# Three 3x3 convolutions read 96 partitions of column-shifted copies, one batch per column tile, in place of nine block-diagonal taps

## The edit

The zero-bordered tile becomes XR: 96 partitions (column shift x channel) by batch, 34 rows and 32 columns. The map is written into it three times with a column shift of -1, 0 and 1. VectorE writes the two shifted copies and ScalarE the middle one, per batch and in two parts of rows (17, then 15). The convolution contracts over the 96 partitions, one matmul per row tap and batch, with a 96x32 weight and its output in the batch's own 32 partitions of the bank: 12 matmuls of 512 columns per half in place of 9. XNB is now filled by VectorE, from the map before normalisation, where ScalarE copied it. Layer 2 takes its extremes from the raw map and scales them afterwards. GpSimd's border memset covers XR (96 x 4352 elements) in place of XNP (128 x 1156). Weights are loaded in nine DMAs, not three.

```diff
-        XNP = sb("XNP", [P, WP, WP])
-        XN = XNP[:, 1:H + 1, 1:W + 1]
+        XR = sb("XR", [KC, B, H + 2, W])
+        SHIFTS = ((1, W, 0), (0, W, 0), (0, W - 1, 1))
+        XN = YR[:, :].rearrange("p (a b) -> p a b", a=H)
-        CONVW = [sb(f"CONVW{n}", [P, TAPS, P]) for n in range(3)]
+        CONVW = [sb(f"CONVW{n}", [KC, K, C]) for n in range(3)]
...
-            nc.gpsimd.memset(XNP[:, :, :], 0.0).then_inc(border_zero, 1)
+            nc.gpsimd.memset(XR[:, :, :, :], 0.0).then_inc(border_zero, 1)
...
+            def shifted_copies(n, map):
+                act.wait_ge(gn_scale, n)
+                act.wait_ge(border_zero, 1)
+                for h in range(2):
+                    src_rows = slice(0, 17) if h == 0 else slice(17, H)
+                    dst_rows = slice(1 + src_rows.start, 1 + src_rows.stop)
+                    for b in range(B):
+                        part = slice(b * C, (b + 1) * C)
+                        ins = nc.scalar.activation(
+                            XR[C:2 * C, b, dst_rows, :], map[part, :].rearrange("p (a b) -> p a b", a=H)[:, src_rows, :],
+                            ACT.Identity, bias=SHIFT[part, :], scale=RSTD[part, :])
+                    ins.then_inc(copy_act, 1)
...
-                act.wait_ge(xnb_zero, 1)
-                act.wait_ge(gn_done, n + 1)
-                for b in range(B):
-                    part = slice(b * C, (b + 1) * C)
-                    nc.scalar.copy(XNB[part, :, b * W:(b + 1) * W], XN[part, :, :]).then_inc(s["xnb_ready"], 1)
-
+                shifted_copies(n, X)
...
+                nc.vector.scalar_tensor_tensor(SHIFT[:, :], MV[:, 0:1], -1.0, RSTD[:, :], ALU.mult,
+                                               ALU.mult).then_inc(gn_scale, 1)
+                dve.wait_ge(border_zero, 1)
+                for h in range(2):
+                    src_rows = slice(0, 17) if h == 0 else slice(17, H)
+                    dst_rows = slice(1 + src_rows.start, 1 + src_rows.stop)
+                    for b in range(B):
+                        part = slice(b * C, (b + 1) * C)
+                        for kx in (0, 2):
+                            x0, x1, sx = SHIFTS[kx]
+                            ins = nc.vector.tensor_scalar(
+                                XR[kx * C:(kx + 1) * C, b, dst_rows, x0:x1], maps[part, src_rows, sx:sx + x1 - x0],
+                                MV[part, 0:1], RSTD[part, :], ALU.subtract, ALU.mult)
+                    ins.then_inc(copy_dve, 1)
+                if n != 2:
+                    dve.wait_ge(xnb_zero, 1)
+                    for b in range(B):
+                        part = slice(b * C, (b + 1) * C)
+                        nc.vector.tensor_scalar(XNB[part, :, b * W:(b + 1) * W], maps[part, :, :], MV[part, 0:1],
+                                                RSTD[part, :], ALU.subtract, ALU.mult
+                                                ).then_inc(S1["xnb_ready"] if n == 1 else S3["xnb_ready"], 1)
...
-            link(nc.vector.tensor_reduce(RMAX[:, 0:1], XN, AX.XY, ALU.max))
-            link(nc.vector.tensor_reduce(RMAX[:, 1:2], XN, AX.XY, ALU.min))
+            nc.vector.tensor_reduce(RMAX[:, 0:1], RES[:, :], AX.X, ALU.max)
+            link(nc.vector.tensor_reduce(RMAX[:, 1:2], RES[:, :], AX.X, ALU.min))
+            link(nc.vector.tensor_scalar(RMAX[:, :], RMAX[:, :], MV[:, 0:1], RSTD[:, :], ALU.subtract, ALU.mult))
...
                 for j in halves:
-                    for t in range(TAPS):
-                        ky, kx = t // K, t % K
-                        ins = nc.tensor.matmul(D_BANK[j][:, :].rearrange("p (a b) -> p a b", a=16), CONVW[n][:, t, :],
-                                               XNP[:, 16 * j + ky:16 * j + ky + 16, kx:kx + W],
-                                               start=(t == 0), stop=(t == TAPS - 1))
-                        if midway and t == TAPS // 2:
+                    pe.wait_ge(copy_dve, 2 * n + j + 1)
+                    pe.wait_ge(copy_act, 2 * n + j + 1)
+                    for ky in range(K):
+                        for b in range(B):
+                            ins = nc.tensor.matmul(
+                                D_BANK[j][b * C:(b + 1) * C, :].rearrange("p (a b) -> p a b", a=16), CONVW[n][:, ky, :],
+                                XR[:, b, 16 * j + ky:16 * j + ky + 16, :], start=(ky == 0), stop=(ky == K - 1))
+                        if midway and ky == 1:
                             midway()
                     ins.then_inc(done, 1)
```

More of the change, by code:

```diff
@@ L38 @@
 PXPAD = B * HW + SPX
-WP = W + 2
+KC = K * C
 VC = HALVES * TAPS * 16
@@ L209, in build @@
         RSTD = sb("RSTD", [P, 1])
+        SHIFT = sb("SHIFT", [P, 1])
         POOLED = sb("POOLED", [P, 1])
@@ L231, in build @@
         gn_done = sem("gn_done")
+        gn_scale, copy_dve, copy_act = sem("gn_scale"), sem("copy_dve"), sem("copy_act")
         ft0_zero = sem("ft0_zero")
@@ L307, in _ @@
             for n in range(3):
-                sp.dma_start(CONVW[n][:, :, :], A[f"convw{n}"]).then_inc(ld_w1, 16)
+                for x in range(K):
+                    sp.dma_start(CONVW[n][x * C:(x + 1) * C, :, :],
+                                 A[f"convw{n}"][0:C, x:TAPS:K, 0:C]).then_inc(ld_w1, 16)
             for n in range(2):
@@ L462, in _ @@
             nc.gpsimd.memset(HAT[:, :], 0.0).then_inc(hat_zero, 1)
-            pool.wait_ge(ld_w1, 96)
+            pool.wait_ge(ld_w1, 192)
             row_sums(S1)
@@ L685, in _ @@
             root(2)
+            shifted_copies(2, RES)
             root(3)
@@ L706, in normalise @@
                 link(nc.vector.reciprocal(RSTD[:, :], STD[:, :]))
+                maps = map[:, :].rearrange("p (a b) -> p a b", a=H)
                 if n == 0:
[L708 to L711, removed]
+                    nc.vector.tensor_scalar(XN, maps, MV[:, 0:1], RSTD[:, :], ALU.subtract, ALU.mult).then_inc(gn_done, 1)
+                    dve.wait_ge(gn_done, 1)
+                    return
+                nc.vector.scalar_tensor_tensor(SHIFT[:, :], MV[:, 0:1], -1.0, RSTD[:, :], ALU.mult,
[19 more added lines that the diff above has]
+                                                ).then_inc(S1["xnb_ready"] if n == 1 else S3["xnb_ready"], 1)
             def evacuate_columns():
@@ L1044, in row_layer @@
                 return last_positions
-            dve.wait_ge(ld_w1, 96)
+            dve.wait_ge(ld_w1, 192)
             def add_bias_and_map(j):
@@ L1232, in weighted_rows @@
                                          start=True, stop=True).then_inc(s["fc_mm"], 1)
-                pe.wait_ge(gn_done, n + 1)
                 conv(convw, s["ox_mm"])
@@ L1331, in _ @@
             sample()
-            pe.wait_ge(ld_w1, 96)
+            pe.wait_ge(ld_w1, 192)
             row_layer(S1, 1, 0, WR[0])
-            pe.wait_ge(gn_done, 3)
             conv(1, conv2_mm, (0,))
```

## The program it belongs to

```python
x = x + _L0_conv_ref(_gn(x), ...)   # modulated deformable convolution, offsets from 1x1 products
x = x + _L1_conv_ref(_gn(x), ...)   # offsets: 3x3 convolution, 27 outputs; then bilinear samples, weights
x = x + _L2_conv_ref(_gn(x), ...)   # a plain 3x3 convolution, 32 outputs, input masked by max |x| > 1e-6
x = x + _L3_conv_ref(_gn(x), ...)   # offsets: 3x3 convolution, 18 outputs; then samples, weights
```

## The kernel as it stood

| What | Value |
|---|---|
| median of 3 runs | 537.86 us |
| profiled execution: its time / its span | 538.82 us / 536.9 us |
| busy: PE, DVE, ACT, POOL | 476.1, 426.9, 392.2, 274.6 us |
| conv matmuls (L1213) | 108 records of 128x512, 51.6 us busy, median 592 ns |
| conv of layer 1, layer 2, layer 3: first matmul | at 295.79, 406.43, 427.98 us |
| four copies into XNB (L645, ACT), layers 1 and 3 | 4.25 and 4.24 us |
| layer 1: normalise, transpose of the first half's offsets | start at 294.38 and 306.85 us |
| two memsets between them (L930, L931, DVE) | 0.91 and 0.54 us |
| weighted rows from row 4 on (L1231, PE) | start at 316.62 (layer 1) and 446.50 us (layer 3) |
| 446.5 to 462.5 us: PE busy, granted clock | 14.86 of 16.0 us, 1.00 |
| 295.7 to 300.6 us and 406.4 to 409.8 us: granted clock | 0.51 and 0.51 |
| 428.0 to 431.0 us: granted clock | 1.00 |

### Its profile

The page is one execution under the profiler, slowest core; times in us unless marked ns, Lnnn a source line. Parts: engine busy times, 40 slices in busy tenths (PEclk is TensorE's granted clock), DMA queues, the critical chain, the costliest instruction groups (busy, mean ns, idle before and its releaser), DMA issues.

```text
span 536.9 us, 11372 instructions
## 1 busy us (share of the span) xinstructions
PE 476.1 (89%) x3335; PEld 417.5 (78%) x3335; DVE 426.9 (80%) x667; ACT 392.2 (73%) x526; POOL 274.6 (51%) x189
## 2 busy tenths in 40 slices
PE   1396899999999999999993999999967799999993
PEld 0393599999999999999993457999963346899993
DVE  4887788989989898999995255999994435599997
ACT  5188899999999999999993386887740146787770
POOL 7334656666666666666663600667760000176773
PEclk9999599999999999999996899999997999999998
DMA  4430000000000000000000000000000000000000
GB/s 139 119 126 1 1 1 1 0 0 0 0 0 0 0 0 0 0 0 0 0 0 0 1 0 1 2 0 0 0 1 0 0 1 0 2 1 0 0 1 39
DMA packets 2994, 5.88 MB, mean 11 GB/s; under 512 B 814, under 2 KB 1839, under 8 KB 2973
## 3 DMA queue, kind: packets, MB, share of 16 engines
q1 hardware_dynamic: 2543, 5.38, 3.3%
q10 hardware_dynamic: 432, 0.26, 0.2%
HBM read 4.07 MB, written 0.52 MB: 9 GB/s over the span
## 4 chain that ended last, share of the span: by engine, by line
PE 69%; DVE 11%; issue 9%; ACT 6%; POOL 3%; DMA 1%; DVEq 0%; POOLq 0%; ACTq 0%
PE PB L1143 30%; PE PB L1250 14%; PE PB L1127 6%; PE PB L1231 5%; PE PB L1213 5%; PE PB L1158 4%; PE PB L1150 3%; DVE ROWH L963 2%; POOL HAT L462 1%; ACT HAT L630 1%; ACT ARENA L588 1%; PE PB L1314 1%; DVE ROWD L903 1%; PE PB L1096 1%; DVE PROD L963 1%
## 5 line engine op out<-in xcount | busy, mean ns | idle before, releaser
L1143 PE MATMUL PB<-ARENA,HAT 128*128 x1152 | 183.2, 302 | 0.3 <-issue 0.3
L1143 PEld LDWEIGHTS PB<-ARENA,HAT 128*128 128x128 f32 x1152 | 162.6, 191 | 3.5 <-issue 1.4
L1250 PE MATMUL PB<-ARENA,HAT 128*128 x1152 | 130.8, 276 | 2.6 <-ACT ARENA L637 2.4
L1250 PEld LDWEIGHTS PB<-ARENA,HAT 128*128 128x128 f32 x1152 | 129.4, 192 | 4.6 <-issue 4.0
L761 DVE TENSOR_TENSOR PROD<-PB,ROWH 128x480 f32<-128x480 f32 x192 | 117.6, 652 | 19.0 <-PE PB L1143 15.9
L630 ACT ACTIVATE HAT<-ROWH,PCONST 32x1152 f32<-32x1152 f32 x72 | 90.2, 1252 | 10.2 <-PE PB L1250 9.1
L494 ACT ACTIVATE HAT<-PB 128x512 f32<-128x512 f32 x153 | 85.6, 599 | 10.0 <-PE PB L1127 9.3
L502 ACT ACTIVATE HAT<-HAT,PCONST 128x1024 f32<-128x1024 f32 x66 | 83.0, 1257 | 3.1 <-DVE HAT L788 2.6
L388 POOL TENSOR_TENSOR PROD<-PROD 128x720 f32<-128x720 f32 x32 | 53.8, 1681 | 59.6 <-DVE PROD L761 59.6
L773 DVE TENSOR_REDUCE VAL<-PROD 128x144 f32<-128x1440 f32 x64 | 78.8, 1273 | 4.8 <-DVE PROD L761 1.5
L1213 PE MATMUL PB<-XNP,CONVW 128*128 128x512 f32 x108 | 51.6, 636 | 16.4 <-DVE XNP L709 16.4
(11 more groups left out here) (143 smaller groups left out, 540.3 us busy)
## 6 DMA issues: line engine op xcount, KB each, us to landing
CONVW<-in_convw SPq DMA_DIRECT2D x3, 576.0 KB, 4.6
X<-in_x SPq DMA_DIRECT2D x1, 512.0 KB, 4.1
ARENA<-PROD SPq DMA_DIRECT2D x4, 128.0 KB, 2.3
ARENA<-RES SPq DMA_DIRECT2D x4, 128.0 KB, 2.4
out<-RES SPq DMA_DIRECT2D x1, 512.0 KB, 2.6
ROWD<-in_selb SPq DMA_DIRECT2D x1, 495.0 KB
TOGEN<-in_togen SPq DMA_DIRECT2D x1, 288.0 KB
WR<-in_wr SPq DMA_DIRECT2D x2, 144.0 KB, 5.5
```

The source lines that it names most:

```text
L1143: ins = nc.tensor.matmul(o, lhs, rhs, start=True, stop=True)
L1250: ins = nc.tensor.matmul(Z_BANK[j * 2 + k][:, (t - a) * R_COLS:(t - a + 1) * R_COLS].rearrange("p (y o) -> p y o", y=R_WIN), HATR[:, parit ...
```

## On the chip

Slower: a run takes 4.3% more time than it did.

The changed kernel takes 562.82 us (median of 10 runs, 559.61 to 565.09); the kernel before, run beside it, 539.99 us (537.31 to 546.22). The ratio is 1.0427, 95% interval 1.0377 to 1.0478: slower. The kernel before scatters by 9 us from run to run by itself, so terms of a few microseconds are read from the two profiled spans, 536.9 and 559.0 us, a difference of 22.1. The two profiled executions took 538.82 and 560.96 us, both near the low end of their kernel's runs.

What follows compares the result with a forecast made beforehand. The prediction took VectorE's transpose of the first half's offsets, queued behind new copies, fills and memsets, to set the pace in layers 1 and 3. Its terms over start, layers and clock sum to +15 us: 552 us, between 543 and 562.

Steps and rivals of the forecast that it cites:

- What bounds layers 1 and 3: Layers 1 and 3: VectorE's transpose of the first half's offsets sets the pace, not the end of the convolution.
- Layer 3, forecast +4.5 us: Layer 3, ahead of the transpose: copies about 9 us, XNB fills 3.3, memsets 1.45; 14 us for 9.6, about +4.5.
- Layer 1, forecast +6 us: Layer 1, ahead of the transpose: about +2.5 us, up to +9 as VectorE's scalar passes wait for GpSimd's HAT memset; +6 taken.
- The start, forecast +2.7 us: Kernel start: border memset grows from 1.06 to about 3.7 us, shifting the memset chain that holds the scaling pass: +2.7.
- TensorE's clock, forecast +2.5 us over both layers: Layers 1 and 3: TensorE idles longer ahead of the weighted rows and may start them at half clock: +2.5 us.
- Layer 2, forecast -0.5 us: Layer 2: shorter matmuls traded for the copies, about -0.5 us.
- The column tiles: Convolution's first half on TensorE: shorter by an estimated 3 to 6 us if the four column tiles overlap.

## Afterwards

### Why the prediction was right in direction and too small

The change was forecast at 552 us with a range of 543 to 562, and to be slower by over 2%. It is slower, by 4.3% (1.0377 to 1.0478), at 562.82 us, just above the range. The forecast added 15 us to 537.86; measured side by side the kernels differ by 22.8 us (539.99 and 562.82), so the sum was 7 to 8 us short, and that the time came out above the range and not just inside it depends also on the kernel before, which took 2 us more this time. The main cause is the work that the change puts on VectorE ahead of the first transpose of offsets in layers 1 and 3: 14.9 of the 22.1 us between the profiled spans (536.9 and 559.0), of which the largest single part, 8.2 us, is VectorE standing still for GpSimd memsets in layer 1, 7.4 of them for one memset of 9216 columns.

- **What bounds layers 1 and 3.** The forecast said: not the end of the convolution, but the transpose behind it, which now queues behind copies and fills. Right. The convolutions fell from 51.6 to 24.7 us of TensorE, and the row loops still began 15.5 us (layer 1) and 22.2 us (layer 3) later. With the fills of XNB (the block-diagonal map from which TensorE makes the weighted rows) given back to ScalarE, the transposes came 3.4 and 1.8 us sooner after the normalisation's statistics, and the span fell by 5.6 us to 553.4.
- **Layer 3, forecast +4.5 us.** It was +4.8: sixteen copies in 8.95 us (9 forecast), 3.32 us of fills (3.3), two memsets. Right in mechanism and size.
- **Layer 1, forecast +6 us: the step that failed, in size.** The mechanism was named, a VectorE scalar pass (one tensor input, two scalars) that waits while GpSimd runs a memset. The wait was the term mis-sized: +2.5 us without it, up to +9 with it, and +6 taken, which is 3.5 us of wait. Measured was +10.2 us, and even the upper end was below what the forecast's own figures give for a full wait, 2.5 + 7.78 = 10.3. The +2.5 does not follow from its own queue either: 14 us against the 12.5 of before is +1.5. Without the wait the stretch would have grown by 1.9 us; the wait costs 8.2 (17.18 us for sixteen copies that take 8.95 in layers 2 and 3), nearly all in one copy of 7.97 us beside a memset of 8.04 us (7.78 where it runs undisturbed). With the memset held back the copies took 9.77 us, and the next VectorE pass of this kind beside it, a copy of 108 columns, grew from 0.22 to 5.15 us and ended with the memset. With the copies written with a second tensor input they took 11.86 us beside the unmoved memset, none over 0.77 us, and the span fell by 6.4 us. A wait of this kind has to be counted at up to the full length of the memset, once a pass can fall behind it. The Trainium skill, in SBUF — State Buffer, section "Who interferes with whom", has it so: a VectorE instruction in a two-port mode (copy and tensor_scalar can run in one) and a GpSimd instruction take the shared ports for the whole instruction, and the other is blocked; one with two SBUF inputs outside such a mode collides with a GpSimd instruction that reads SBUF and not with one that only writes it, as a memset does. By that rule the second form of the copies runs free of the memset, and the trace agrees, with 0.69 to 0.77 us for each of the sixteen.
- **The start, forecast +2.7 us.** It was +3.1: a memset of 3.73 us in place of 1.06 on the GpSimd chain that the scaling pass waits for. The other 0.4 us is for the most part a wait the other way: a GpSimd copy of 32 columns took 0.66 us in place of 0.21, behind VectorE's normalising pass. With only the border zeroed it took 0.21 us again, TensorE's first transposes were back at 22.17 us (25.20 with the change, 22.09 before), and the span fell by 2.7 us.
- **TensorE's clock, forecast +2.5 us over both layers.** Right in mechanism, too small: 4.4 us. TensorE stood idle for 9.5 us ahead of the fifth of the 32 weighted rows (0.9 before the change) and was granted 0.50, that is 1.2 GHz of 2.4, over the next 4 us; from there the rows took 18.3 us in each layer in place of 16.1. With ten matmuls of no use in that gap the granted clock was 1.00, the rows took 16.0 and 16.1 us, and the span fell by 3.9 us.
- **Layer 2, forecast -0.5 us.** It was -0.3. By the timelines its faster convolution is paid for by the copies (first matmul 4.9 us behind the reciprocal deviation, 1.1 before) and by two reductions that now start behind all of them, 9.3 us after it and not 1.1; no run tests this split.
- **The column tiles.** The forecast had the first half of the convolution shortened by 3 to 6 us. From the first matmul to ScalarE's bias it took 4.6 us in both layers, for 8.0 before in layer 3 and 10.3 in layer 1, so it is 3.4 and 5.8 us shorter. Both halves together took 7.10 us in layer 1, with the granted clock at 0.55 over the first four, for 18.03 before. The Trainium skill, in TensorE: Matmul & The Clock Gate, Part 3, says that matmuls placed in different tiles of the array, column tiles among them, run at the same time; 48 records of 512 columns in 7.10 us, where 36 took 15.72 at full clock, agree with it. The line of before, layer 3, beside the first matmul at 427.98:

```profile
436.01 0.69 ACT L621 ACTIVATE PROD<-PB,BIAS 128x512 f32<-128x512 f32 x1 [3.75 <-PE PB L1213]
```

The terms left over against the forecast are 4.2 us (layer 1), 1.9 (clock) and 0.9 (start, layers 2 and 3), together the 7 us by which the sum of 15 was short of the 22.1 between the spans. With three of the causes taken away together (layer 1's copies written with a second tensor input, XNB filled by ScalarE, only the border zeroed) the kernel took 547.23 us, span 545.2. What stays open is how VectorE and GpSimd take turns: three copies slipped in around two short memsets in layer 1, while at the start the scaling pass got no turn between three memsets in a row. No run here tells why.

### What to carry to other kernels

Before making a matmul stage shorter, look at what starts next and on which engine; if layout copies for the faster matmul go onto that engine, ahead of that step, the gain is gone and more. A VectorE scalar pass or copy within SBUF has to be checked against the GpSimd memsets in the same stretch, and a long one that overlaps can cost its whole length (7.97 us for a copy of 0.57 here); a form with two tensor inputs, slower by itself (0.76 us), can be the faster one beside a memset. Work taken off TensorE can come back as half clock in the stage behind it.

### What the runs showed that was not expected

- The wait goes both ways: the two memsets of 576 columns took 0.85 and 0.84 us beside the copies with one tensor input and 0.58 us beside those with two.
- VectorE's memset (0.91 us for 1024 columns) and its transpose (0.71 us) ran at full speed beside the 7.78 us GpSimd memset; a copy of 108 columns right behind them waited 5 us.
- Ten matmuls in each of layers 1 and 3, whose results nobody reads, made the kernel 3.9 us shorter.
